# An adaLN block with attention and eight experts: experts as 39 tiles of 128 rows over resident weights, attention in one interleaved order

**Profiler page.** The page is one execution under the profiler, slowest core; times in us unless marked ns, Lnnn a source line. Parts: engine busy times, 40 slices in busy tenths (PEclk is TensorE's granted clock), DMA queues, the critical chain, the costliest instruction groups (busy, mean ns, idle before and its releaser), DMA issues.

```text
span 3308.2 us, 37403 instructions; the slowest of 8 cores (3249.0 to 3308.2 us)
## 1 busy us (share of the span) xinstructions
PE 2581.1 (78%) x12690; PEld 1163.0 (35%) x12690; DVE 952.7 (29%) x1802; ACT 998.8 (30%) x1381; POOL 713.2 (22%) x710
## 2 busy tenths in 40 slices
PE   0336377777777777619999999999999999999991
PEld 0103133333333333314444444444444444444440
DVE  0143356555655664840110011011001001101105
ACT  0241044454444545513212322221232222122120
POOL 1100400000000000023323332333333333233224
PEclk9958688888888889859999999999999999999996
DMA  9700200000000001329999999999999899999976
GB/s 160 78 26 0 38 1 7 7 1 7 7 7 1 7 1 36 109 59 159 180 181 177 157 177 180 175 165 160 167 159 172 160 165 177 147 169 161 169 120 216
DMA packets 107893, 351.18 MB, mean 106 GB/s; under 512 B 17232, under 2 KB 17984, under 8 KB 106688
## 3 DMA queue, kind: packets, MB, share of 16 engines
q0 software_dynamic: 86752, 309.76, 56.7%
q1 hardware_dynamic: 20960, 39.03, 3.8%
HBM read 597.77 MB, written 28.33 MB: 189 GB/s over the span
## 4 chain that ended last, share of the span: by engine, by line
PE 63%; DVE 15%; issue 8%; ACT 6%; another core or an unknown queue 5%; DMA 1%; POOL 1%; DVEq 1%; ACTq 0%; SPq 0%; POOLq 0%
PE psBig L385 40%; PE psB L385 15%; PE psC L385 8%; DVE m_all L680 7%; DVE m_all L684 2%; ACT mu_b L957 1%; ACT hx L919 1%; PE psC L562 1%; DVE arena L644 1%; DVE arena L646 1%; ACT af L966 1%; DMA x_in<-x_tok 1%; DVE ysum L884 1%; ACT arena L947 0%
## 5 line engine op out<-in xcount | busy, mean ns | idle before, releaser
L1133 POOL DMA_INDIRECT ring<-w,idx_w x480 | 492.7, 1026 | 1129.0 <-PE psBig L385 616.3
L385 PE MATMUL psBig<-ring,a_sb 128*128 128x512 bf16 x2208 | 609.7, 379 | 0.1
L385 PE MATMUL psBig<-xgT,ring 128*128 128x512 bf16 x2304 | 523.4, 384 | 20.2 <-ACT a_sb L1021 15.0
L680 DVE TENSOR_REDUCE m_all<-psBig 128x1 bf16<-128x512 f32 (+3 forms) x640 | 374.7, 611 | 178.1 <-PE psBig L385 120.6
L385 PE MATMUL psBig<-arena 128*128 128x512 bf16 (+3 forms) x640 | 233.9, 378 | 167.5 <-DVE m_all L680 152.1
L385 PE MATMUL psB<-ring,a_sb 128*128 128x512 bf16 x1088 | 344.1, 379 | 0.0
L385 PEld LDWEIGHTS psBig<-xgT,ring 128*128 128x128 bf16 x2304 | 227.3, 99 | 302.0 <-issue 38.2
L869 DVE TENSOR_TENSOR yt<-psBig,bias 128x512 f32<-128x512 f32 x69 | 47.7, 692 | 964.3 <-PE psBig L385 697.8
L1021 ACT ACTIVATE a_sb<-psBig,stab 128x512 bf16<-128x512 f32 x288 | 196.8, 687 | 391.0 <-PE psBig L385 348.2
L385 PEld LDWEIGHTS psBig<-ring,a_sb 128*128 128x128 bf16 x2208 | 214.0, 98 | 245.9 <-issue 2.6
L1011 ACT ACTIVATE xgT<-psC,stab 128x512 bf16<-128x512 bf16 x120 | 93.2, 777 | 656.4 <-PE psC L562 643.4
(11 more groups left out here) (192 smaller groups left out, 2296.7 us busy)
## 6 DMA issues: line engine op xcount, KB each, us to landing
y_d<-y_sb SPq DMA_DIRECT2D x60, 256.0 KB
arena<-wmodT POOLq DMA_DIRECT2D x8, 1536.0 KB, 66.7
x_in<-x_tok SPq DMA_DIRECT2D x16, 512.0 KB, 3.4
out<-x SPq DMA_DIRECT2D x16, 512.0 KB
ring<-w,idx_w POOLq DMA_INDIRECT x480
x_sb<-xT POOLq DMA_DIRECT2D x8, 512.0 KB, 18.4
arena<-wqkT POOLq DMA_DIRECT2D x16, 256.0 KB, 4.0
xn_d<-xn SPq DMA_DIRECT2D x16, 256.0 KB, 2.1
```

What stands on the lines that cost most here:

```text
L385: return e.matmul(out, lhsT, rhs, start=start, stop=stop, skip_group_check=True)
L680: e.reduce_max(m_all[:, tgt:tgt + 1], PA[ci % 2][:, 0:n], axis=AX, negate=True).then_inc(*v_pa.up(ci))
L1133: e.indirect_dma_start(ring[n % NRING][:], None, src, bass.IndirectOffsetOnAxis(ap=idx_w[:, u:u + 1], axis=0), bounds_check=r_tab).then_in ...
```

**Starting point.**

| what | value |
| --- | --- |
| time, median of 3 runs | 3271.48 us (3269.41 to 3423.53) |
| span of the profiled execution, slowest core | 3308.2 us |
| spans of the 8 cores in it | 3249.0 to 3308.2 us |
| busy: TensorE (PE), its weight loads (PEld) | 78%, 35% |
| busy: VectorE, ScalarE, GpSimd | 29%, 30%, 22% |
| HBM read, written by the core | 597.77 MB, 28.33 MB |

**Computes.**

```python
mod = (_silu(L0_c) @ L0_wmod).reshape(L0_c.shape[0], 6, 1, -1)     # sa, ca, ga, sb, cb, gb
h = _layernorm(x) * (1 + ca) + sa
xn = _layernorm(h) * ln_gamma + ln_beta                            # attention has its own
Q, K, V = split(xn @ W_qkv.T)                                      # 16 heads of 64
A = softmax(where(causal, Q @ K.T * scale, -inf))
x = x + ga * ((A @ V) @ W_o.T)
h = _layernorm(x) * (1 + cb) + sb
top_vals, top_idx = jax.lax.top_k(h @ Wg, 2)
comb = one_hot(top_idx) * softmax(top_vals) * alpha
for e in range(8):
    hdn = _layernorm(h, ln_w[e], ln_b[e])
    a = gelu(hdn @ fc1_w[e] + fc1_b[e])                            # 1024 -> 4096
    out = out + (a @ fc2_w[e] + fc2_b[e]) * comb[:, e:e + 1]       # 4096 -> 1024
x = x + gb * out
```

**Patch.** The whole kernel is written anew, with the same inputs and the same arithmetic.

- Experts: 39 tiles of 128 rows, again as many as any routing can need. 16 buffers of 128 x 4096 hold all the weights of one expert in four quarters: A and B are halves of the first matrix, C and D of the second. In step s, TensorE does A of tile s, B of tile s-1, C of tile s-2 and D of tile s-3, chunk by chunk. Each chunk is loaded again for every tile, but the index of a tile whose expert is that of the tile before has 4096 added, which puts it out of bounds of the table, and such a descriptor moves nothing. In the first product the weights are stationary and 128 rows move; in the second the activations are stationary and 512 columns of the weights move.
- Rows are scatter-added by DMA into the output in HBM, which already holds the residual; the scratch tensor and the last gather are gone.
- Attention: blocks of 512 queries of one head, two key blocks a step, in one order in which row maxima, Q/K projections and four of the modulation products are spread by estimated costs; the product with V lags two steps. The output projection is put in at the end of it.
- Start: only two modulation matrices are loaded ahead; the norms are computed by tokens in four groups of 512, transposed on TensorE, with V and the first Q and K behind each group.

The core of the diff:

```diff
-UB = 512
-UT = UB // 128
-NU = (2 * T - NE) // UB + NE
-NSL = NU * UT
-NRING = 12
+NU = (2 * T - NE) // 128 + NE
+LEAD = 24.0
...
+    MAIN = {"full": 1.1, "diag1": 1.0, "diag2": 0.6}
+    side = [(it, c, b) for b, g in enumerate(groups) for it, c in g]
+    flat = [s for g in mains for s in g]
+    per_m = [sum(MAIN[s["kind"]] for s in flat if s["p"] == p) for p in range(NP)]
+    per_s = [sum(c for _, c, b in side if b // 8 == p) for p in range(NP)]
...
+    target = LEAD
+    while state["cum"] < target:
+        emit_side()
+    for n, s in enumerate(flat):
+        while not ready(s["b"]):
+            emit_side()
+        out.append(("score", s))
+        if n >= 2:
+            out.append(("av", flat[n - 2]))
...
+        target += MAIN[s["kind"]] / per_m[s["p"]] * per_s[s["p"]]
+        while state["pos"] < len(side) and state["cum"] < target:
+            emit_side()
+        if state["pos"] >= len(side) and wo_ok:
+            lim = 3 * 4 * (wo_ok[0] if n >= wo_ok[1] else wo_ok[0] - 1)
+            if wo_pos < lim:
+                out.append(wo_items[wo_pos])
+                wo_pos += 1
...
+ORDER = [("A", j) for j in range(4)] + [("B", j) for j in range(4)] + \
+        [("C", j) for j in range(4)] + [("D", j) for j in range(4)]
+PLACE = {("D", 0): 0, ("D", 1): 1, ("D", 2): 2, ("D", 3): 3, ("C", 3): 4}
+for _j in range(4):
+    PLACE[("A", _j)] = 5 + _j
+    PLACE[("B", _j)] = 9 + _j
+for _j in range(3):
+    PLACE[("C", _j)] = 13 + _j
+LAG = {"A": 0, "B": 1, "C": 2, "D": 3}
...
-    y_d = nc.dram_tensor("y_d", [NSL * 128, D], BF16).ap()
-    out = nc.dram_tensor("out", [T, D], F32, kind="ExternalOutput").ap()
+    out = nc.dram_tensor("out", [T + 128, D], F32, kind="ExternalOutput").ap()
...
-        ring = [at("ring%d" % i, (128, 2048), BF16, (64 + 4 * i) * kb) for i in range(NRING)]
+        wsl = [at("wsl%d" % i, (128, 4096), BF16, 8 * i * kb) for i in range(16)]
...
+            def up_chunk(x, j, u):
+                nonlocal nf
+                e.wait_ge(*s_w[x, j].at(u))
+                if x == "A" and j == 0:
+                    e.wait_ge(*v_xt.at(u))
+                if nf >= 3:
+                    e.wait_ge(*a_ge.at(nf - 3))
+                w = wsl[PLACE[x, j]]
+                for fl in range(4):
+                    for dc in range(ND):
+                        ins = mm(FB[nf % 3][:, fl * 128:(fl + 1) * 128],
+                                 w[:, (fl * 8 + dc) * 128:(fl * 8 + dc + 1) * 128],
+                                 xgT[u % 3][:, dc * 128:(dc + 1) * 128], dc == 0, dc == ND - 1)
+                ins.then_inc(*t_ch[x].up((u, j)))
+                nf += 1
+            def down_chunk(x, j, u):
+                half = 0 if x == "C" else 1
+                e.wait_ge(*s_w[x, j].at(u))
+                if j == 0:
+                    if x == "C":
+                        e.wait_ge(*a_ge.at(("B", u, 3)))
+                    if u >= 1:
+                        e.wait_ge(*v_yp.at((x, u - 1)))
+                w = wsl[PLACE[x, j]]
+                for kl in range(8):
+                    kt = 8 * j + kl
+                    av = a_lo[u % 4] if kt < 16 else a_hi[u % 3]
+                    ins = mm(OB[half], av[:, (kt % 16) * 128:(kt % 16 + 1) * 128],
+                             w[:, kl * 512:(kl + 1) * 512], kt == 0, kt == NFC - 1)
+                ins.then_inc(*t_ch[x].up((u, j)))
+            gather_transpose(0)
+            for s in range(NU + 3):
+                for j in range(4):
+                    if s < NU:
+                        up_chunk("A", j, s)
+                    if 0 <= s - 2 < NU:
+                        down_chunk("C", j, s - 2)
+                    if 0 <= s - 1 < NU:
+                        up_chunk("B", j, s - 1)
+                    if 0 <= s - 3 < NU:
+                        down_chunk("D", j, s - 3)
+                    if j == 1 and s + 1 < NU:
+                        gather_transpose(s + 1)
+        def vector(e):
...
+            step(e.scalar_tensor_tensor(idx_ws[:], us[:], 4096.0, uw[:], ALU.mult, ALU.add), "idx")
...
+            def weigh(x, u):
+                half = 0 if x == "C" else 1
+                o = half * 512
+                e.wait_ge(*t_ch[x].at((u, 3)))
+                if x == "C":
+                    e.wait_ge(*s_b2[u % 3].at(u))
+                    if u >= 2:
+                        e.wait_ge(*s_sc[u % 2].at(u - 2))
+                e.tensor_tensor(yb[u % 2][:, o:o + 512], OB[half], bias2[u % 3][:, o:o + 512],
+                                ALU.add).then_inc(*v_yp.up((x, u)))
+                e.wait_ge(*v_yp.at((x, u)))
+                e.scalar_tensor_tensor(yb[u % 2][:, o:o + 512], yb[u % 2][:, o:o + 512],
+                                       gate[:, u:u + 1], gb_r[:, o:o + 512], ALU.mult,
+                                       ALU.mult).then_inc(*v_y.up((x, u)))
+            gathered(0)
...
+            def load_w(x, j, u, idx):
+                src = {"A": w1s[j], "B": w1s[4 + j], "C": w2s[j], "D": w2s[4 + j]}[x]
+                e.indirect_dma_start(wsl[PLACE[x, j]][:], None, src,
+                                     bass.IndirectOffsetOnAxis(ap=idx[:, u:u + 1], axis=0),
+                                     bounds_check=r_tab, oob_is_err=False).then_inc(
+                                         *s_w[x, j].up(u, 16))
...
+            def scatter(u):
+                e.wait_ge(*v_y.at(("D", u)))
+                if u >= 1:
+                    e.wait_ge(*s_sc[(u - 1) % 2].at(u - 1))
+                e.indirect_dma_start(out, bass.IndirectOffsetOnAxis(ap=idx_s[:, u:u + 1], axis=0),
+                                     yb[u % 2][:], None, bounds_check=r_out,
+                                     compute_op=ALU.add).then_inc(*s_sc[u % 2].up(u, 16))
...
+                for j in range(4):
+                    for x in "ACBD":
+                        u = s + 1 - LAG[x]
+                        if 1 <= u < NU:
+                            e.wait_ge(*t_ch[x].at((u - 1, j)))
+                            load_w(x, j, u, idx_ws)
+                    if j == 0 and 0 <= s - 4 < NU:
+                        scatter(s - 4)
```

More of the change, by code:

```diff
@@ L53, in at, with now, blk @@
         return self.handle, self.table[key] if self.strict else self.table.get(key, 1)
-def chunks(lo, hi, step):
-    return [(a, min(a + step, hi)) for a in range(lo, hi, step)]
+    def now(self):
+        return self.handle, self.n
+def blk(p, q, hl):
+    return (p * 4 + q) * 2 + hl
 def attention_steps():
[L63 to L70, removed]
-                ci += 1
[L73 to L79, removed]
-                ci += 1
[L81 to L132, removed]
@@ L135 @@
-STEPS = attention_steps()
-PA_BY = {f["ci"]: ("s" if kind == "mrow" or (kind == "qkv" and f["ci"] % 2 == 0) else "v")
-         for kind, f in STEPS if "ci" in f}
-LAST_CI = max(PA_BY)
+    groups = []
+    mains = []
+    nb = 0
+    for p in range(NP):
+        for q in range(4):
+            for hl in range(2):
+                b = blk(p, q, hl)
+                g = []
+                if hl == 0 and p > 0:
+                    g.append((("qkv", dict(p=p, qk=0, q=q)), 1.2))
+                    g.append((("qkv", dict(p=p, qk=1, q=q)), 1.2))
+                if b > 0:
+                    late = [(("mtr", dict(b=b - 1)), 0.3)]
+                else:
+                    late = []
+                k = 0
+                for ql in range(4):
+                    for j in range(q + 1):
+                        n = 512 if j < q else ql * 128 + 128
+                        g.append((("max", dict(b=b, p=p, q=q, hl=hl, qt=4 * q + ql, j=j,
+                                               n=n, diag=(j == q), first=(k == 0))),
+                                  0.16 + n / 960.0))
+                        k += 1
+                        if k == 3:
+                            g += late
+                g.append((("mred", dict(b=b, q=q)), 0.2))
+                if b == 4 * NP * 2 - 1:
+                    g.append((("mtr", dict(b=b)), 0.3))
+                groups.append(g)
+                st = []
+                for r in range(2 * q):
+                    st.append(("full", (2 * r, 2 * r + 1)))
+                st.append(("diag1", (4 * q, 4 * q + 1)))
+                st.append(("diag2", (4 * q + 2, 4 * q + 3)))
+                steps = []
+                for i, (kind, kcs) in enumerate(st):
+                    steps.append(dict(b=b, p=p, q=q, hl=hl, kind=kind, kcs=kcs, n=nb,
+                                      first=(i == 0), stop=(i == len(st) - 1)))
+                    nb += 1
+                mains.append(steps)
@@ new lines, in attention_steps @@
+    for n, (i, half) in enumerate([(i, half) for i in (GA, GB, CB, SB) for half in range(2)]):
+        groups[10 + 3 * n].append((("mod", dict(i=i, half=half)), 1.0))
+    MAIN = {"full": 1.1, "diag1": 1.0, "diag2": 0.6}
[3 more added lines that the diff above has]
+    per_s = [sum(c for _, c, b in side if b // 8 == p) for p in range(NP)]
+    out = []
```

(195 more changed lines are left out.)

1683 lines of the change are left out of this document (828 added, 855 removed).

**Predicted.** TensorE was taken to set the experts' pace, nearly tied with DMA. Start 150, attention 640, projection, norm and routing 120 and experts 1230 us sum to 2140, forecast as 2160 us, range 2030 to 2340.

**Outcome.** Change in run time: -20.7%.

The changed kernel takes 0.793 of the time before (95% interval 0.788 to 0.798): 2597.83 and 2605.19 us beside 3269.41 and 3271.48 us. Two more runs of each kernel are left out, as they fell in a slower state of the chip (in those of the changed kernel cores were granted 0.82 to 0.84 of the clock); with them the medians are 2706.15 and 3347.51 us.

The account below looks back on a forecast made before the run.

Parts of the forecast that it names:

- TensorE's time by rows: Experts: 7680 rows become 4992; a tile is 256 x 57 + 64 x 216 ns and transposes, about 29 us.
- the skipped loads as the condition: Experts: only a new expert brings 16.8 MB, over four steps, 26 us a step at 164 GB/s; out-of-bounds descriptors cost less than real ones.
- all four terms: Whole kernel: start 150, attention 640, projection, norm and routing 120, experts 1230 us; sum 2140 us.
- A tile takes 29 us, a step 31.5 us, the experts 1230 us: Experts: TensorE about 29 us a tile, DMA about 30 us a step, nearly tied; 39 x 31.5 = 1230 us.
- The allowance for DMA: Experts: 31.5 us taken a step, as TensorE's 29 us and DMA's about 30 us nearly tie.
- Attention takes 640 us instead of 1000: Attention: TensorE's columns 563 us at clock 0.86, VectorE's maxima 375 us; with waits 640 us instead of 1000.
- Projection, norm and routing stay near 120 us: Between attention and experts: these stages were to stay near 120 us.
- The start takes 150 us: Before attention: 370 us become about 150, as two of six modulation matrices are waited for and norms run in groups.
- The way to the other side: Experts: out-of-bounds descriptors cost as much as real ones, 102 us a tile, kernel 4900 us; slower overall got chance 0.02.

**Why the prediction was wrong in size.**

**The main cause of the measured outcome is that TensorE works off 4992 rows for 7680, which the resident weights make possible.** The experts' stage went from 1819 to 1375 us on the slowest core. With the tiles raised from 39 to 60, so that the rows were 7680 again, the stage took 1827 us to the kernel's end on an undisturbed core, as long as the 1819 us before, at 29.2 us an added tile. With all 39 tiles loading their weights it took 4072 us, 104.4 us a tile at 170 GB/s. The prediction had both: TensorE's time by rows, and the skipped loads as the condition.

The direction and the mechanism of the experts were right. The sum was 2140 us for a span of 2603 us: on the slowest core all four terms were too small, the experts by 145 us, attention by 134, the part between attention and the experts by 112 and the start by 72.

- *A tile takes 29 us, a step 31.5 us, the experts 1230 us.* Right on the shorter die: 1211 us from the first matmul to the end on core 0, with 55.6 ns for a 128-column matmul where 57 were taken. The allowance for DMA, 31.5 for 29 us, was needed: TensorE waited 33.5 us for weights and 29.5 us for VectorE there. The term failed on the other die, 1375 us. There TensorE's instructions came in fits: 233 gaps of 0.45 to 1.9 us, 142 us in all beyond 216 ns each, many in the middle of a chunk, at nearly the same granted clock (0.97 for 0.98). With 60 tiles the gaps were there also with 39 GB/s of traffic, so weight traffic is not their cause. With half the matmuls of twice the columns in the first product they fell to under a half, and the dies' difference from about 225 to 30 us on one chip. The prediction priced the 320 matmuls of a tile by columns alone and put nothing for their number; the kernel before, at 9.3 to 9.7 instructions a us, had 1 to 16 such gaps a core in the whole stage, so its trace could not show the cost. What makes the gaps stays open.
- *Attention takes 640 us instead of 1000.* It took 774 us (to the last exp, with 5 of the 16 token tiles of the projection in it). The 1000 us were misread: 77 of them, behind the last exp, were output projection, so attention had taken 922. The columns were counted right and the clock was better than assumed, 0.97. The waits were mis-sized: TensorE stood 138 us of 710 in one strict order with two banks, behind maxima and copies. With the maxima taken over a quarter of the columns, the experts began 70 to 92 us earlier.
- *Projection, norm and routing stay near 120 us.* They took 232 us. The 120 us were what followed after 12 of 16 projected tiles; from the last exp on, the kernel before had taken 198. And the work did not keep its pace: by the new order it became a ring, a tile per 13.5 us for 6.9 before, through TensorE, VectorE, a square and a copy on ScalarE. With the copy put ahead of the square a tile took 7.4 us and the experts began 65 us earlier. A second wait, 42 us of idle TensorE until the first rows came through a queue filled with 11 MB of weights, cost nothing by itself: with 4 of the 11 weight chunks loaded ahead it went, and came back as a 50 us wait for weights.
- *The start takes 150 us.* It took 222: the first rows land at 55.5 us, the first product for V starts at 91, and four groups follow one another every 37 us, in each of which norm, transposes, V and the first Q and K wait for one another, at a mean granted clock of 0.78. No run was made on it; this is read from the trace alone.

The way to the other side that the prediction named, skipped descriptors that cost as much as real ones at 4900 us, is what the run with all loads shows (5365 us); the change does not have it.

**What to carry to other kernels.**

Cut an expert's rows into tiles as small as the moving side allows once its weights stay resident: the cost is then columns, here 55.6 ns per 128. But count instructions too: tiles of 128 columns ask for 21.6 instructions a us of TensorE, and the die that took them with breaks lost over a tenth of the stage; more columns per instruction lowered that loss here. Cut two kernels at the same event before you compare their stages: a stretch named attention that holds 77 us of projection hides how fast the projection was. When one order is made for all engines, follow one tile through every bank and queue until the same bank is needed again; such a ring costs more than the work that it orders.

**What the runs showed of the hardware.**

- Two dies with the same clock (0.92) and the same work differed by 5% (2452.3 and 2576.5 us by the median). From the experts' first matmul on, gaps of 0.45 to 1.9 us in TensorE's stream hold 139 to 183 us beyond the matmuls' own spacing on the four cores of the longer die, 6 to 16 us on the others. That is more than the difference, as the shorter die waited more: 63 us for weights and VectorE on core 0, 20 us for weights on core 5. In the later runs the longer die was the other one. The kernel before and the one that loads all weights, at 6 to 10 instructions a us on TensorE, had 1 to 27 such gaps a core on both dies.
- An indirect DMA whose 128 indices are out of bounds moves nothing and still takes GpSimd 1.0 us to issue; 31 of 39 tiles went so. The HBM counter of the profile counts it in full (1422.54 MB with and without the skips).
